# A graph-attention and graph-convolution layer on one core: a reordered software pipeline, s2 through HBM, and a subtraction moved to VectorE

**Profile.** One profiled execution on the slowest core, in us unless ns is written; L12 is line 12 of the kernel. 1 busy time (PEld: TensorE's weight loads), 2 busy tenths in 40 slices (PEclk: granted clock), 3 DMA queues, 4 the chain that ended last, 5 costly groups with the idle time before them and its releaser, 6 DMA issues. The chain is left out here.

```text
span 545.4 us, 10466 instructions
## 1 busy us (share of the span) xinstructions
PE 486.6 (89%) x3416; PEld 444.2 (81%) x3416; DVE 467.0 (86%) x1138; ACT 415.1 (76%) x771; POOL 444.2 (81%) x752
## 2 busy tenths in 40 slices
PE   3387698999999999999999999999999999889974
PEld 3276686898998899898989899889989899779954
DVE  4989987989889988989899988989898988998725
ACT  2548667788787978788887888787987878897642
POOL 0158999798899979997999889997989889978863
PEclk9758999999999999999999999999999999999988
DMA  6931220111013101310014100310103001200102
GB/s 226 385 123 65 78 78 19 61 40 39 22 40 118 38 20 40 128 46 23 20 39 137 30 31 22 135 40 20 41 36 121 1 20 40 98 2 19 40 22 77
DMA packets 16904, 35.18 MB, mean 64 GB/s; under 512 B 2000, under 2 KB 2128, under 8 KB 16848
## 3 DMA queue, kind: packets, MB, share of 16 engines
q1 hardware_dynamic: 16848, 34.48, 18.4%
HBM read 26.08 MB, written 8.39 MB: 63 GB/s over the span
## 5 line engine op out<-in xcount | busy, mean ns | idle before, releaser
L732 PE MATMUL bank_att<-h_hi,pt_hi 128*128 128x256 f32 x512 | 148.9, 291 | 9.8 <-DVE pt_lo L674 9.8
L732 PE MATMUL bank_att<-h_lo,pt_hi 128*128 128x256 f32 x512 | 145.5, 284 | 0.0
L732 PE MATMUL bank_att<-h_hi,pt_lo 128*128 128x256 f32 x512 | 145.4, 284 | 0.0
L732 PEld LDWEIGHTS bank_att<-h_hi,pt_hi 128*128 128x128 f32 x512 | 98.0, 191 | 20.4 <-issue 15.7
L732 PEld LDWEIGHTS bank_att<-h_lo,pt_hi 128*128 128x128 f32 x512 | 98.1, 192 | 0.1
L732 PEld LDWEIGHTS bank_att<-h_hi,pt_lo 128*128 128x128 f32 x512 | 98.0, 191 | 0.0
L760 PE MATMUL bank_acc<-adjT_hi,x1s_hi 128*128 128x512 f32 x256 | 78.8, 423 | 9.7 <-DVE gt_lo L558 6.0
L591 DVE SCALAR_TENSOR_TENSOR score<-score 128x1024 f32<-128x1024 f32 x64 | 85.5, 1336 | 1.8 <-ACT score L499 1.3
L674 DVE TENSOR_TENSOR pt_lo<-bank_pt,pt_hi 128x512 fp32r<-128x512 f32 x128 | 82.0, 680 | 1.3 <-ACT pt_hi L484 0.6
L847 PE MATMUL bank_pt<-ident,prob 128*128 128x128 f32 x512 | 68.6, 278 | 14.8 <-DVE prob L582 10.5
L474 ACT ACTIVATE elu<-bank_att,per_row 128x256 f32<-128x256 f32 x64 | 30.4, 475 | 67.0 <-PE bank_att L732 57.3
(11 more groups left out here) (118 smaller groups left out, 1186.3 us busy)
## 6 DMA issues: line engine op xcount, KB each, us to landing
xT_sb<-xT_d SPq DMA_DIRECT2D x32, 256.0 KB, 2.7
x<-x_d SPq DMA_DIRECT2D x32, 256.0 KB, 3.6
out_d<-x SPq DMA_DIRECT2D x32, 256.0 KB, 2.0
adj_sb<-adj_d SPq DMA_DIRECT2D x8, 512.0 KB, 8.0
x<-adjT_d SPq DMA_DIRECT2D x8, 512.0 KB, 3.6
s2b<-W_d SPq DMA_DIRECT2D x1, 256.0 KB, 2.9
s2b<-a_d SPq DMA_DIRECT2D x1, 256.0 KB, 5.0
score<-W_d SPq DMA_DIRECT2D x1, 256.0 KB, 6.1
```

The source lines that it names most:

```text
L732: mm = pe.matmul(bank, lhs[l](p), rhs[r](p), start=first and j == 0, stop=last and j == len(passes) - 1, skip_group_check=skip)
```

**Starting point.**

- median of three runs: 547.76 us
- the profiled execution's own time: 547.5 us
- its span in the trace: 545.4 us
- PE busy: 486.6 us (89%)
- PE weight loads busy: 444.2 us (81%)
- VectorE (DVE) busy: 467.0 us (86%)
- ScalarE (ACT) busy: 415.1 us (76%)
- GpSimd (POOL) busy: 444.2 us (81%)
- DMA from and to HBM: 34.48 MB, 18.4% of 16 engines

**Computes.**

```python
h = x @ W                                   # per batch
s1, s2 = h @ a1, h @ a2
e = leaky_relu(s1[:, :, None] + s2[:, None, :], 0.2) * adj
att = softmax(e, axis=2)
x = layernorm(x + elu(att @ h + beta * h))
norm_adj = adj * deg**-0.5 [:, None] * deg**-0.5 [None, :]    # 0 where deg is 0
x = layernorm(x + norm_adj @ (x @ W1) + bias)
```

**Change tried.** The order of every engine's step is new. TensorE transposes the probabilities of tile n+1 first, then does attention half 0, one piece of h or of W1, attention half 1, the second piece, and the accumulation. The exponential runs one tile further ahead and is written in place over the score, so `prob` goes; `SR`, the depth of the per-row rings, becomes 3. s2 of batches 1 to 7 is stored to HBM and loaded back as a broadcast; batch 0 keeps the transposes. `x1s_lo`, which GpSimd made in two operations, is one operation of VectorE; `xs_hi`/`xs_lo` have two buffers, and their rest is made by GpSimd alone. The output pairs of a batch move one step later.

```diff
-SR = 2
+SR = 3
@@ sync
+            def broadcast_s2(b):
+                sp.wait_ge(s_ready, (b + 1) * T)
+                sp.dma_start(s2_rows_d[b % 2].rearrange("m p -> p m"), s12[:, b % 2, :, 1],
+                             allow_slow_non_contiguous=True).then_inc(s2_stored, 16)
+                sp.wait_ge(s2_stored, b * 16)
+                sp.wait_ge(z_ready, b * T)
+                sp.dma_start(s2b[:, :], s2_rows_d[b % 2:b % 2 + 1].rearrange("o m p -> o (m p)").to_broadcast([P, N])
+                             ).then_inc(s2b_in, 16)
@@ gpsimd, step
-                    pool.tensor_tensor(elu[:, :], x1[:, s, :], dis[:, k:k + 1].to_broadcast([P, D]),
-                                       ALU.mult).then_inc(x1s_done, 1)
-                    pool.wait_ge(x1s_rounded, n - 1)
-                    pool.wait_ge(x1s_done, n - 1)
-                    pool.tensor_tensor(x1s_lo[:, t % 2, :], elu[:, :], x1s_hi[:, t % 2, :].bitcast(F32),
-                                       ALU.subtract).then_inc(x1s_split, 1)
@@ vector
+            def rest_of_x1s(b, u, t):
...
+                dve.scalar_tensor_tensor(out=x1s_lo[:, t % 2, :], in0=x1[:, slot(u, t, -2), :], scalar=dis[:, k:k + 1],
+                                         in1=x1s_hi[:, t % 2, :].bitcast(F32), op0=ALU.mult,
+                                         op1=ALU.subtract).then_inc(x1s_split, 1)
@@ tensor
+            def transpose_prob(b, t):
+                n = b * T + t
+                pe.wait_ge(prob_ready, n + 2)
+                for i in range(2):
+                    wait(pe, pt_split, n * 2 + 1 + i)
+                    if i == 0 and t > 0 and makes_h(b, t - 1):
+                        pe.wait_ge(h_split, b * T + T + 2 * t)
+                    for j in range(4):
+                        k = 4 * i + j
+                        mm = pe.transpose(bank_pt[i][:, j * P:(j + 1) * P],
+                                          score[:, (n + 1) % ZR, k * P:(k + 1) * P], ident[:, :])
+                    mm.then_inc(pt_done, 1)
...
             def step(b, half, u, t):
                 n = b * T + t
+                if live(b, t, 1) and n != 0:
+                    transpose_prob(b, t)
                 if live(b, t):
                     if t == 0:
                         pe.wait_ge(h_split, b * T + T)
                     wait(pe, elu_done, n)
-                    pe.wait_ge(pt_split, n * 2 + 1)
-                    attend(u, 0)
-                if batch_live(b + 1) and t < 4:
...
-                    make_h(2 * t, [xs_hi, xs_lo], bank_pt[0])
...
-                    make_h(2 * t + 1, [xs_hi, xs_lo], bank_pt[1])
-                if batch_live(b + 1) and t == 5:
...
-                    s2_rows(b + 1, 1 - u, 0)
+                    attend(n, u, 0).then_inc(att_half_done, 1)
+                if n == 0:
+                    transpose_prob(b, t)
+                filler(b, u, t, 0)
                 if live(b, t):
-                    pe.wait_ge(pt_split, n * 2 + 2)
-                    attend(u, 1).then_inc(att_done, 1)
-                if batch_live(b + 1) and t == 5:
-                    pe.wait_ge(s2b_ready, b * 2 + 3)
-                    s2_rows(b + 1, 1 - u, 1)
-                if live(b, t, 1):
...
-                            mm = pe.transpose(bank_pt[i][:, j * P:(j + 1) * P], prob[:, k * P:(k + 1) * P],
-                                              ident[:, :])
-                        mm.then_inc(pt_done, 1)
+                    attend(n, u, 1).then_inc(att_done, 1)
+                filler(b, u, t, 1)
```

More of the change, by code:

```diff
@@ L185, in steps, with makes_h @@
                 step(g // T, g // T // 2, g // T % 2, g % T)
+        def makes_h(b, t):
+            return batch_live(b + 1) and b >= 0 and t < 4
         def x0_part(buffer, q):
@@ L197, in slot, with out_bank, out_pair @@
             return (T * u + t + shift) % XS
-        def out_bank(b, q):
-            return [bank_mix, bank_att, *bank_pt][q if isinstance(b, int) and b == B else 0]
+        def out_bank(c, q):
+            return [bank_mix, bank_att, *bank_pt][q if c == B - 1 else 0]
+        def out_pair(b, t):
+            if b == B and t >= 4:
+                return b - 1, t - 4
+            if b < B and t >= 5 and batch_live(b - 1):
+                return b - 1, t - 5
+            if t == 0 and batch_live(b - 2):
+                return b - 2, PAIRS - 1
+            return None
         def last_pair(b, q):
-            return isinstance(b, int) and b * PAIRS + q == B * PAIRS - 1
+            return b * PAIRS + q == B * PAIRS - 1
         def adjT_step(b, t):
@@ L223, in load_xT @@
                 m = b * PAIRS + q
-                if isinstance(b, int) and b == 0:
+                if b == 0:
                     wait(sp, x_split, m - 1)
@@ new lines, in store_out, with reload_x @@
+            def store_out(c, q):
+                s = slot(c % 2, 2 * q)
+                sp.wait_ge(result_ready, c * PAIRS + q + 3)
+                if last_pair(c, q):
+                    sp.wait_ge(last_result_ready, 1)
+                sp.dma_start(out[c * PAIRS + q], x1[:, s:s + 2, :]).then_inc(out_done[s // 2], 16)
+            def reload_x(b, q):
+                if 2 <= b < B:
+                    sp.wait_ge(out_done[slot(b % 2, 2 * q) // 2], b // 2 * 16)
+                    load_x(b, b % 2, q)
@@ new lines, in round_ @@
+            def round_(b):
+                if batch_live(b + 1):
+                    load_xT(b + 1, 2)
+                reload_x(b, 3)
+                if batch_live(b + 1):
+                    load_xT(b + 1, 3)
+                for q in range(2):
+                    if batch_live(b + 2):
+                        load_xT(b + 2, q)
+                if batch_live(b + 1):
+                    broadcast_s2(b + 1)
+                store_out(b - 1, 0)
+                store_out(b - 1, 1)
+                reload_x(b + 1, 0)
+                store_out(b - 1, 2)
+                reload_x(b + 1, 1)
+                reload_x(b + 1, 2)
+                store_out(b - 1, 3)
@@ L349, in step @@
                                        ALU.mult).then_inc(shift_done, 1)
[L350 to L354, removed]
+                if out_pair(b, t):
+                    c, q = out_pair(b, t)
+                    m = c * PAIRS + q + 1
+                    two = slice(q % 2 * 2, q % 2 * 2 + 2)
                     pool.wait_ge(result_ready, m)
@@ L366, in step @@
                                        ALU.mult).then_inc(oshift_done, 1)
-                if live(b, t, 2):
-                    k = (t + 2) % SR
-                    pool.wait_ge(max_done, n + 3)
+                if live(b, t, -2):
+                    s = slot(u, t, -2)
+                    if n == 2:
+                        pool.wait_ge(bias_in, 16)
+                    pool.wait_ge(x1s_split, n - 1)
+                    pool.tensor_tensor(x1[:, s, :], x1[:, s, :], bias_bc[:, :], ALU.add).then_inc(x1b_done, 1)
+                if makes_h(b, t) and t < 3:
+                    rest_of_x(b + 1, t + 1)
+                if makes_h(b + 1, 0) and t == 7:
+                    rest_of_x(b + 2, 0)
+                if live(b, t, 3):
+                    k = (n + 3) % SR
+                    pool.wait_ge(max_done, n + 4)
                     pool.tensor_tensor(neg_max[:, k:k + 1], row_max[:, k:k + 1], neg_one[:, 0:1],
@@ L438, in _, with make_z @@
             nc.scalar.activation(w1_hi[:, :, :], w1_raw, ACT.Copy).then_inc(w1_rounded, 1)
+            for i in range(2):
+                copy_s2(i)
+            def make_z(n):
+                m = n + 3
+                if m % T == 0:
+                    if m == 0:
+                        act.wait_ge(s2b_ready, 2)
+                    else:
+                        act.wait_ge(s2b_in, m // T * 16)
+                if m == 1:
+                    act.wait_ge(w_split, 3)
+                wait(act, pt_done, 2 * n + 4)
+                nc.scalar.activation(score[:, m % ZR, :], s2b[:, :], ACT.Identity,
+                                     bias=s12[:, m // T % 2, m % T, 0:1]).then_inc(z_ready, 1)
@@ new lines, in exp_of, with round_pt @@
+            def exp_of(n):
+                k = (n + 2) % SR
+                act.wait_ge(negmax_done, n + 3)
+                nc.scalar.activation(score[:, n % ZR, :], score[:, n % ZR, :], ACT.Exp,
+                                     bias=neg_max[:, k:k + 1],
+                                     accum_out=row_sum[:, k:k + 1]).then_inc(exp_done, 1)
+            def round_pt(n, i):
+                act.wait_ge(pt_done, n * 2 + 3 + i)
+                wait(act, (att_half_done, att_done)[i], n + 1)
+                nc.scalar.activation(pt_hi[:, 4 * i:4 * i + 4, :], bank_pt[i][:, :].rearrange(
+                    "p (k q) -> p k q", k=4), ACT.Copy).then_inc(pt_rounded, 1)
@@ L440, in step @@
             def step(b, half, u, t):
                 n = b * T + t
+                gt_step = batch_live(b - 1) and t in (2, 3)
+                if n == -1:
+                    round_pt(n, 0)
```

(133 more changed lines are left out.)

305 lines of the change are left out of this document (94 added, 211 removed).

**Estimate beforehand.** The prediction took VectorE to become the bound at 57.4 us per period and put the period at 58.2 us, 1.8 us less; over seven periods 547.8 - 12.6 = 535 us, between 522 and 552 us 8 times in 10.

**Effect.** Run time went up by 20.9%.

The changed kernel takes 661.77 us (median of four runs, 659.88 to 663.11) against 547.03 us, a ratio of 1.2087 with a 95% interval of 1.2035 to 1.2139: 115 us slower.

What follows compares the result with a forecast made beforehand.

Steps and rivals of the forecast that it cites:

- such waits: In the middle's eight-tile period: some waits stay beyond VectorE's work, period 58.2 us against VectorE's 57.4 us.
- the strongest way to lose: s2's store and broadcast through HBM: if 3 us per batch stick out, 21 us, 556 us; slower by over 0.5%: 0.18.
- will no longer hold anything up: GpSimd, nearly as busy as VectorE, loses scaling and subtraction, 60.2 + 53.0 us in all, and delays nothing any more.
- the sum of VectorE's work: VectorE per eight-tile period: 54.0 us plus 3.4 us makes 57.4 us, so VectorE becomes the bound.
- the 477 ns of the moved operation: VectorE's one new operation per tile for x1s_lo, priced like the ELU's operation of 477 ns.
- the gain of the forecast: Period in the middle 1.8 us shorter, at 58.2 us; over seven periods 12.6 us less.
- the 3.8 put down for the operation: VectorE's added operation, 8 x 0.48 = 3.8 us per batch, before 0.4 us less for the small x part.
- TensorE's new order: Transposing first, with h or W1 between attention halves, gives ScalarE and VectorE time to empty banks: few waits inside a step.

**Why the prediction was wrong.**

It forecast 535 us, 12 us faster; the kernel took 662 us, 115 us slower. The sizes were nearly right and the step from sizes to time was wrong.

The main cause of the outcome is that the new order makes one engine's queue wait for another's late work, or for a DMA, while no engine's work per period grew by more than 6 us: the period of eight tiles, one step for each, grew from 60.4 to 75.6 us with VectorE busy 56.5 us in it (54.3 before). The forecast allowed 0.8 us per period for such waits (58.2 us against VectorE's 57.4); beyond VectorE's work there were 19.1. Two causes were measured alone and make 76 of the 115 us; the rest was not isolated.

- **s2 through HBM, 46 us.** With the store and the broadcast left out alone (the scores then use the first batch's s2), the kernel took 615.9 us. The store of 1024 separate floats needs 8.2 to 10.7 us, the broadcast 3.4 to 6.0 more, and one step hides only part of it; each time ScalarE, VectorE and then TensorE stand still. The forecast put nothing into its sum for this path, but named it as the strongest way to lose, with 3 us per batch sticking out. ScalarE alone waited 38.2 / 7 = 5.5 us, and the run gives 46 / 7 = 6.6 us per batch. The mechanism of that rival was right and its size, guessed from a broadcast of 256 KB that landed in 5.0 us, was half of what came: the load gave no price for the scattered store.
- **GpSimd's queue, 30 us.** With its x subtraction moved behind the negated maximum and nothing else changed, the kernel took 631.8 us. In four steps of eight GpSimd waited there for the last operation of VectorE's step, then worked 1.28 us, and only then negated a maximum that had been ready for 3 us; the next exponential waited for such a negation, 103.5 us in the whole kernel, and 30.3 us after the move. The forecast said that GpSimd, with 113 us less to do, "will no longer hold anything up". That is the step whose mechanism failed: an engine busy 53% of the time held up the others by the order of its queue. The 30 us are net, since GpSimd's operations then collide with VectorE's, whose busy time rose from 487.7 to 506.9 us for the same instructions.
- **What is left, 35 us, of open cause.** With both of these removed, and both h pieces in one bank (an edit that alone gained nothing, 664.4 us), the kernel took 582.6 us. Of the 35 us over the kernel before, 5 lie ahead of the first batch's step 0, 3 in the end, and 26 in two steps of six batches: those that make h and also split the accumulator of the batch before, 20.4 us together in a late batch where the kernel before takes 15.5. The rest nets to 1 us. The forecast summed VectorE's work over a period; that says nothing of a single step, and with the first h piece split earlier in these steps (575.5 us) VectorE idles only 0.53 us of the 9.8 us of one of them. Yet that isn't shown to be the change's own loss. In the changed kernel itself the two steps are 18.5 us, 3.0 us longer than before, and VectorE is busy 14.2 us of them. With both causes removed VectorE is busy 18.0 us of 20.4, and by an estimate 2.6 of these are collisions that the edit of GpSimd's order brought: the scaling takes 1.20 us instead of 0.33 in both steps, and the rounding of x 0.85 instead of 0.41, twice. No run separated VectorE's work from these collisions.

What held: the sum of VectorE's work, 56.5 us per period for 57.4 forecast, and the 477 ns of the moved operation, sized exactly. The kernel before with the low half of the scaled tile moved to VectorE alone takes 543.1 us, ratio 0.992, so in the old order that part costs nothing. But it isn't the gain of the forecast: VectorE's busy time rose by 2.2 us per period instead of the 3.8 put down for the operation, the period grew by 0.5 us, and the 4.7 us came from the start and the end. No run shows a gain from TensorE's new order: where its steps ran without gaps, 7.1 us with the two causes above removed, the kernel before took 7.0 to 8.2.

TensorE's clock took part, but as a follower. After TensorE had stood still for 2.46 us at 314.5 to 316.9 us and had worked again for a microsecond, the granted clock was 0.50, the lower level of 1.2 GHz, for three microseconds of full work; its busy time rose from 487 to 515 us with slightly fewer matmuls, and went back to 488.6 us when the HBM path was left out. How much of the 46 us is the clock wasn't isolated.

**What to carry to other kernels.**

A sum of an engine's work over a period is only a lower bound: here VectorE's 56.5 us stood in a period of 75.6. When buffers are one step deep, go through the steps one by one. Draw each engine's queue in order and ask of every instruction ahead of a short, urgent one what it waits for; an engine that idles half of the time can set the pace. When you move an instruction in such a queue, compare the durations of the others before and after: the remedy here cost VectorE 19 us. Price a round trip through memory by its count of separate elements and by how long before its use the data is ready. The transposes that it replaced took TensorE 1.3 us per batch in the kernel before; putting them back into the new order was not tried.

**What the hardware showed that was not expected.**

The store of s2 moves 4 KB in 1024 pieces. The stretches of one microsecond after its issue at 316.46 us in the changed kernel show its packets, and then nothing until the broadcast:

```profile
317.00:318.00 1.00, 1.00 (x10) 1.00 (x11) 0.72 (x4) 0.00 (x0) 0.25 (x1) 0.99 0.60 12
318.00:319.00 1.00, 1.00 (x7) 1.00 (x7) 0.12 (x2) 0.98 (x1) 0.73 (x2) 0.50 0.23 16
319.00:320.00 1.00, 1.00 (x6) 1.00 (x6) 0.80 (x1) 0.17 (x1) 0.84 (x3) 0.50 0.00 0
320.00:321.00 1.00, 1.00 (x7) 1.00 (x6) 0.49 (x2) 0.47 (x1) 0.47 (x1) 0.50 0.00 0
...
326.00:327.00 1.00, 1.00 (x11) 1.00 (x10) 1.00 (x5) 0.28 (x2) 0.05 (x1) 1.00 0.00 0
```

The DMA engines are busy for about a microsecond (0.60 and 0.23 of two), and the completion that releases the broadcast comes at 327.2 us, more than 8 us after the last packet; from 319 us on the DMA share is 0.00 in every microsecond. An output store of 256 KB lands in 2.0 us in the median. The Trainium skill, "DMA: Bandwidth & Descriptors", section "Anatomy of one DMA — SWDGE (gpsimd) path", says of another kind of issue than this one that the fixed cost of a DMA is mostly the wait until the last byte is confirmed, HBM being the slowest target. The trace agrees in so far as nothing moves in the last 8 us; what is waited for it doesn't show, and its 8 us are several times the 2 us that the page gives.

VectorE operations took up to 3.6 times as long beside an operation of GpSimd. With the x subtraction at the end of GpSimd's step, the scaling of 128x128 probabilities takes 1.20 us (from 386.20 us, in the kernel with the HBM path left out and both h pieces in one bank as well) instead of 0.33 us (the second line, of the changed kernel), and ends 0.14 us after GpSimd's subtraction:

```profile
385.96 1.30 POOL L338 TENSOR_TENSOR xs_lo<-xT_sb,xs_hi 128x512 fp32r<-128x512 f32 x1 [0.36 <-DVE xs_hi L549]
...
374.19 0.33 DVE L618 SCALAR_TENSOR_TENSOR score<-beta_ident,per_row,score 128x128 f32<-128x128 f32 x1
```

VectorE's statistics operation, with one input, overlapped the first 0.25 us of the subtraction and took its usual 0.41 us. The Trainium skill, "SBUF — State Buffer", section "SBUF: two separate sides", says that the two engines share a port pair which one instruction holds for its whole length, and that VectorE operations with two SBUF inputs need it, against a GpSimd operation that reads SBUF; the trace agrees. So the edit of GpSimd's order bought its 30 us net of such collisions. The groups by shape, first of the changed kernel, then with the subtraction moved and nothing else changed:

```profile
L618 DVE SCALAR_TENSOR_TENSOR score<-beta_ident,per_row,score 128x128 f32<-128x128 f32 x64 | 31.1, 485 | 0.0
L566 DVE CAST xs_hi<-xT_sb 128x512 fp32r<-128x512 f32 x28 | 11.5, 412 | 0.0
...
L618 DVE SCALAR_TENSOR_TENSOR score<-beta_ident,per_row,score 128x128 f32<-128x128 f32 x64 | 42.9, 671 | 0.0
L566 DVE CAST xs_hi<-xT_sb 128x512 fp32r<-128x512 f32 x28 | 20.5, 731 | 0.0
```

These two groups grew by 20.8 us, VectorE's whole busy time by 19.2.
